# A Mamba layer and a quantised FFN on 8 cores: gates, softplus halves and turns moved among the slots of the scan

### What does this kernel compute?

```python
x = x + attn(layernorm(x))          # x: (4, 512, 512)
x = x + ffn(layernorm(x))           # 4-bit weights, dequantised by groups

def attn(h):                        # D_IN = 1024, N = 16, R = 32
    x, gate = split(h @ W_in.T)
    x = silu(causal_conv4(x) + conv_b)
    ts, Bm, Cm = (rms(t) for t in split(x @ W_x.T))
    dt = softplus(ts @ W_dt.T + b_dt)
    A = -exp(A_log)
    for t in range(512):
        state = state * exp(dt[t] * A) + (dt[t] * x[t]) * Bm[t]
        y[t] = (state * Cm[t]).sum(over N)
    y = (y + x * D) * silu(gate)
    return y @ W_out.T
```

### Which lines change?

The gates 4 to 7 of `g` are multiplied in slots 4, 8, 12 and 16 (before: 4 and 5 ahead of the slots, 6 and 7 in slots 8 and 12), and Silu runs on four tiles each in slots 2 and 18 (before: six in slot 3, two in slot 26). The last two sums of the softplus are done in halves, history first, and the history gain follows the first half. TensorE does the arguments and the group's sum before the carry's turn; ScalarE copies the carry's transpose a slot earlier. Products with zeros are added into `yp` in slots 4k + 1, and two matmuls whose output nobody reads stand ahead of the slots. The tail sums of VectorE move ahead of the weighting and the read product. The clearing of padded tiles is spread over four slots from 26.

```diff
-    CATCH_UP, BLANK_SLOT, PAD_SLOT = NG4 + 1, 14, GROUPS - 5
+    CATCH_UP, BLANK_SLOT, PAD_SLOT = NG4 + 1, 18, GROUPS - 6
-    LATE_GATES, GATE_TILES = DT - 2, (4, 5)
+    LATE_GATES, GATE_TILES = 4, range(3, 7)
+    SILU_SLOTS = (2, 18)
-        gate_p = [bank[3], bank[1], bank[2], bank[6], bank[6], bank[6], bank[7], bank[7]]
+        gate_p = [bank[3], bank[1], bank[2], bank[6], *[bank[7]] * 4]
...
-        def softplus_end(engine, d):
+        def softplus_end(engine, d, part):
...
-            engine.tensor_tensor(grown, grown, less_one[:, :], ALU.subtract).then_inc(sum_step, 1)
+            engine.wait_ge(sum_step, n)
+            engine.tensor_tensor(grown, grown, less_one[:, SPLIT[part]], ALU.subtract).then_inc(sum_step, 1)
             engine.wait_ge(soft_done, LN * d)
-            engine.wait_ge(sum_step, 2 * d)
-            engine.tensor_tensor(grown, grown, ln_one[:, :], ALU.add).then_inc(dt_done, 1)
+            engine.wait_ge(sum_step, n + 1)
+            engine.tensor_tensor(grown, grown, ln_one[:, SPLIT[part]], ALU.add).then_inc((dth_done, dt_done)[part], 1)
+        def softplus_rest(engine, d):
+
+            softplus_end(engine, d, 0)
+            history_gain(engine, d)
+            softplus_end(engine, d, 1)
...
+                def keep_busy(n):
+
+                    for _ in range(n):
+                        pe.matmul(bank[6], ident[:, :], u[:, 0, :], start=True, stop=True)
+
+                def keep_warm(n):
+
+                    for _ in range(n):
+                        pe.matmul(yp, ident[:, :], no_state[:, 0:1].broadcast_to([P, OWN]), start=False, stop=False)
...
                 dt_product(2)
-                gate(4)
-                gate(5)
+                pe.wait_ge(tdtu_done, 2)
+                keep_busy(2)
                 for s in range(1, GROUPS + 1):
-                    for d in at_slot(s, 1):
-                        if d:
-                            turn_carry(d)
                     for h in UNITS_AT.get(s, ()):
                         arguments(h)
                     if 0 <= s - 1 < GROUPS:
                         sum_group(s - 1)
+                    for d in at_slot(s, 1):
+                        if d:
+                            turn_carry(d)
                     if s == 2:
                         turn_gain(2)
                     for d in at_slot(s, LEAD_TURN):
                         if d >= 3:
                             turn_gain(d)
+                            keep_warm(3)
                     for d in at_slot(s, LEAD_DT - 1):
                         if d in GATE_TILES:
-                            gate(d + 2)
+                            gate(d + 1)
                     for d in at_slot(s, 2):
                         if d:
-                            contract(d)
+                            contract(d, 0)
+                            contract(d, 1)
...
                 for s in range(GROUPS):
+                    for h in UNITS_AT.get(s, ()):
+                        exponentials(h)
                     for d in at_slot(s, 1):
                         if d:
-                            copy_carry_t(d)
                             copy_carry(d)
-                    for h in UNITS_AT.get(s, ()):
-                        exponentials(h)
+                    if s < GROUPS - 1:
+                        decays(s + 1)
                     if s == 0:
-                        decays(1)
                         softplus_parts(2)
-                        gate_raw(4)
-                        gate_raw(5)
...
-                    if s == NG4 - 1:
-                        silu_gates(0, LATE_GATES)
-                    if s == NG4:
-                        softplus_parts(3)
...
-                    if s == GROUPS - 6:
-                        silu_gates(LATE_GATES, DT)
+                    if s in SILU_SLOTS:
+                        first = LATE_GATES * SILU_SLOTS.index(s)
+                        silu_gates(first, first + LATE_GATES)
                     for d in at_slot(s, 2):
                         if d:
                             skip_diagonal(d)
+                            copy_carry_t(d)
                     for d in at_slot(s, LEAD_DT):
-                        if d >= 4:
+                        if d >= 3:
                             softplus_parts(d)
...
                     scan_group(s)
+                    for d in at_slot(s, LEAD_TURN):
+                        if d >= 3:
+                            tail_sums(d)
                     mine = UNITS_AT.get(s, ())
                     for h in mine[:1]:
                         weighted(h)
...
-                    for d in at_slot(s, LEAD_TURN):
-                        if d >= 3:
-                            tail_sums(d)
...
+                    late_carry = s > 0 and s % NG4 == NG4 - 1
-                    if 0 <= s + 1 < GROUPS:
+                    if 0 <= s + 1 < GROUPS and not late_carry:
                         enter(s + 1)
                     if 0 <= s + 2 < GROUPS:
                         drive(s + 2)
+                    if s + 1 < GROUPS and late_carry:
+                        enter(s + 1)
...
-                    if s == NG4:
-                        softplus_begin(pool, 3)
-                    if s == NG4 + 1:
-                        softplus_end(pool, 3)
-                        history_gain(pool, 3)
                     for d in at_slot(s, LEAD_DT):
-                        if d >= 4:
+                        if d >= 3:
                             softplus_begin(pool, d)
                     for d in at_slot(s, LEAD_DT - 1):
-                        if d >= 4:
-                            softplus_end(pool, d)
-                            history_gain(pool, d)
+                        if d >= 3:
+                            softplus_rest(pool, d)
```

More of the change, by code:

```diff
@@ L148, in build @@
     ABS, RELU, EXP, ONE_PLUS, MINUS, LN = 1, 2, 3, 4, 5, 6
+    SPLIT = (slice(0, HIST + 1), slice(HIST + 1, L))
     ABS_H, RELU_H, EXP_H, ABS_O, LN_H, EXP_O, RELU_O, LN_O = range(1, 9)
@@ L273, in build @@
         tp_b, rinv_p = bank[3], bank[4][0:SF, :]
-        gate_p = [bank[3], bank[1], bank[2], bank[6], bank[6], bank[6], bank[7], bank[7]]
+        gate_p = [bank[3], bank[1], bank[2], bank[6], *[bank[7]] * 4]
         state = [pair[:, :] for pair in pairs[0:2]]
         args_p = pairs[2][:, :]
-        tp_dtu = [(bank[6] if d == 1 else bank[7])[:, 0:HIST] for d in range(DT)]
+        tp_dtu = [bank[6][:, 0:HIST] if d == 1 else bank[7][:, P:P + HIST] for d in range(DT)]
         dtp = [bank[5] if d == 1 else bank[7] for d in range(DT)]
         dtp_first = (bank[7][:, 0:HIST + 1], bank[6][:, 0:OWN - 1])
-        yp, carry_tp, carry_p = bank[6][:, 0:OWN], bank[7][:, 0:P], bank[7][:, P:P + NS]
+        yp, carry_tp, carry_p = bank[6][:, 0:OWN], bank[7][:, 0:P], bank[7][:, 3 * P:3 * P + NS]
         op = (bank[4], bank[5])
@@ L304, in build @@
             sem(n) for n in ("u_done", "uhi_done", "ulo_done", "wx_used"))
+        dth_done = sem("dth_done")
         first_soft, first_step, less_made = sem("first_soft"), sem("first_step"), sem("less_made")
@@ L352, in softplus_begin @@
             engine.tensor_tensor(grown, grown, expo[:, :], ALU.add).then_inc(sum_step, 1)
-        def softplus_end(engine, d):
-            grown = dt[:, d % 3, :]
+        def softplus_end(engine, d, part):
+            grown, n = dt[:, d % 3, SPLIT[part]], 3 * (d - 1) + 1 + part
             if d == 1:
@@ L360, in softplus_end @@
                 engine.wait_ge(soft_done, LN * (d - 1) + MINUS)
-            engine.wait_ge(sum_step, 2 * (d - 1) + 1)
-            engine.tensor_tensor(grown, grown, less_one[:, :], ALU.subtract).then_inc(sum_step, 1)
+            engine.wait_ge(sum_step, n)
+            engine.tensor_tensor(grown, grown, less_one[:, SPLIT[part]], ALU.subtract).then_inc(sum_step, 1)
             engine.wait_ge(soft_done, LN * d)
-            engine.wait_ge(sum_step, 2 * d)
-            engine.tensor_tensor(grown, grown, ln_one[:, :], ALU.add).then_inc(dt_done, 1)
+            engine.wait_ge(sum_step, n + 1)
+            engine.tensor_tensor(grown, grown, ln_one[:, SPLIT[part]], ALU.add).then_inc((dth_done, dt_done)[part], 1)
         def history_gain(engine, d):
-            engine.wait_ge(*((dt_done, d + 1) if d else (first_step, ALL_H)))
+            engine.wait_ge(*((dth_done, d) if d else (first_step, ALL_H)))
             if d >= 2:
@@ L617, in gate @@
                         pe.wait_ge(first_soft, RELU_O)
[L618 to L621, removed]
                     else:
-                        pe.wait_ge(soft_done, LN * (GATE_TILES[m - 6] - 1) + RELU)
+                        pe.wait_ge(soft_done, LN * (GATE_TILES[m - LATE_GATES] - 1) + RELU)
                     for k in range(KH):
@@ L668, in turn_gain @@
                     elif d in GATE_TILES:
-                        pe.wait_ge(g_raw, d + 3)
+                        pe.wait_ge(g_raw, d + 2)
                     else:
@@ L697, in arguments, with contract @@
```

(85 more changed lines are left out.)

### What did one profiled run look like?

How to read it: one execution, slowest core, us unless ns; L and a number is a source line. 1 busy time by engine, 2 the same in 40 slices (tenths; PEclk the granted TensorE clock), 3 DMA queues, 4 the chain that set the end, 5 groups by cost and what they waited for, 6 DMA issues and landing times.

```text
span 336.4 us, 4851 instructions; the slowest of 8 cores (330.7 to 336.4 us)
## 1 busy us (share of the span) xinstructions
PE 290.0 (86%) x1635; PEld 196.2 (58%) x1635; DVE 261.8 (78%) x320; ACT 199.0 (59%) x409; POOL 201.5 (60%) x182
## 2 busy tenths in 40 slices
PE   6899989899592899799895989859999689999995
PEld 2487645445450466456453545537665578888893
DVE  4799988674855789869859889897986877988832
ACT  3677567765579369649458497657932543534430
POOL 1587561754853826927939669861702369887950
PEclk9999999759896599689699797998999589999999
DMA  6926212993000000000000000000035424365101
GB/s 157 219 71 199 86 47 65 261 335 134 1 0 0 2 1 1 2 0 2 0 0 2 1 0 3 0 0 2 11 109 155 138 64 115 90 179 154 48 2 62
DMA packets 12320, 22.87 MB, mean 68 GB/s; under 512 B 2413, under 2 KB 3925, under 8 KB 12168
## 3 DMA queue, kind: packets, MB, share of 16 engines
q1 hardware_dynamic: 12296, 22.57, 23.6%
HBM read 21.60 MB, written 0.96 MB: 67 GB/s over the span
## 4 chain that ended last, share of the span: by engine, by line
PE 48%; DVE 21%; ACT 13%; issue 11%; POOL 3%; DMA 2%; SPq 1%; DVEq 0%; ACTq 0%; POOLq 0%
PE bank L731 11%; PE bank L695 6%; PE bank L709 6%; PE bank L51 4%; PE bank L52 4%; PE bank L53 4%; PE bank L741 4%; DVE prod L1297 3%; DVE bank L1287 3%; DVE xc L1198 3%; ACT bank L1012 2%; PE bank L625 2%; DMA wraw<-w_in 2%; ACT bank L999 2%; PE bank L763 2%
## 5 line engine op out<-in xcount | busy, mean ns | idle before, releaser
L1488 POOL TENSOR_TENSOR gain<-dtu_o,bb 128x1024 f32<-128x1024 f32 x32 | 76.1, 2378 | 2.9 <-DVE bank L1287 2.7
L1287 DVE TENSOR_TENSOR_SCAN bank<-bank,gain 128x1024 f32<-128x1024 f32 x32 | 73.2, 2288 | 4.0 <-ACT bank L1012 2.5
L731 PE MATMUL bank<-prod,ident 128*128 128x256 f32 x256 | 72.1, 431 | 2.0 <-DVE prod L1297 2.0
L731 PEld LDWEIGHTS bank<-prod,ident 128*128 128x128 f32 x256 | 53.0, 214 | 27.6 <-issue 12.2
L1274 DVE TENSOR_TENSOR e_hist<-bank,dtu_t 128x1024 f32<-128x1024 f32 x32 | 39.1, 1221 | 33.0 <-ACT bank L999 32.6
L695 PE MATMUL bank<-a_diag,tail_dt 32*128 32x512 f32 x128 | 41.0, 737 | 16.4 <-DVE e_hist L1274 12.9
L1012 ACT ACTIVATE bank<-dt,a_neg 128x255 f32<-128x255 f32 x128 | 53.0, 463 | 0.0
L999 ACT ACTIVATE bank<-bank 128x1024 f32<-128x1024 f32 x32 | 32.3, 1010 | 23.7 <-PE bank L695 23.7
L1297 DVE TENSOR_TENSOR prod<-bank,cc 128x1024 f32<-128x1024 f32 x32 | 38.9, 1216 | 0.6
L1541 POOL TENSOR_TENSOR wg_lo<-q,wg_hi 128x512 fp32r<-128x512 f32 (+1 forms) x14 | 17.0, 1226 | 23.0 <-ACT wg_hi L1119 22.9
L1497 POOL TENSOR_TENSOR gain<-gain,carry 128x4 f32<-128x4 f32 x32 | 7.2, 225 | 33.5 <-ACT carry L1024 32.6
(11 more groups left out here) (199 smaller groups left out, 598.7 us busy)
## 6 DMA issues: line engine op xcount, KB each, us to landing
wraw<-w_in SPq DMA_DIRECT2D x16, 256.0 KB, 4.8
q<-qw_gu SPq DMA_DIRECT2D x12, 256.0 KB, 4.0
bb<-bc_scratch SPq DMA_DIRECT2D x4, 512.0 KB, 8.8
cc<-bc_scratch SPq DMA_DIRECT2D x4, 512.0 KB, 13.3
wo<-w_out SPq DMA_DIRECT2D x1, 2048.0 KB, 19.3
q_late<-qw_gu SPq DMA_DIRECT2D x8, 256.0 KB, 3.7
q_late<-qw_d SPq DMA_DIRECT2D x6, 256.0 KB, 4.1
x_raw<-x SPq DMA_DIRECT2D x4, 256.0 KB, 5.9
```

The lines of the kernel that those rows point to most:

```text
L731: last = pe.matmul(yp, ident[:, :], prod[:, s % RP, n, :], start=False, stop=(g4 == NG4 - 1 and n == 3))
L1287: dve.tensor_tensor_scan(state[s % 2], state[s % 2], gain[:, s % RG].rearrange("p n t -> p (n t)"), 0.0, ALU.mult, ALU.add).then_inc(h_don ...
L1488: pool.tensor_tensor(gain[:, s % RG], dtu_o[:, d % 2:d % 2 + 1, :].broadcast_to([P, 4, OWN]), bb[:, 4 * g4:4 * g4 + 4, :], ALU.mult).then_ ...
```

### How fast was the old version?

| | before |
|---|---|
| time, median of 3 | 340.48 us (336.39 to 341.85) |
| profiled execution, its own time | 338.22 us |
| span of the slowest core | 336.4 us |
| TensorE busy in the span | 290.0 us (86%) |
| VectorE busy | 261.8 us (78%) |
| ScalarE busy | 199.0 us (59%) |
| GpSimd busy | 201.5 us (60%) |
| chain that ended last | PE 48%, DVE 21%, ACT 13%, issue 11%, POOL 3% |

### What happened to the run time?

New time over old: 0.9564, so faster.

| | before | after |
|---|---|---|
| time, median | 340.2 us (336.39 to 341.85) | 324.28 us (323.3 to 325.13) |
| ratio, 95% interval | | 0.9564 [0.9511, 0.9616] |
| profiled execution / its span | 338.22 / 336.4 us | 324.48 / 322.3 us |
| span, median of the 8 cores | 335.5 us | 317.8 us |
| granted TensorE clock, whole span, range of cores | 0.902 to 0.917 | 0.939 to 0.957 |

The change made the kernel 4.4% faster. The times of the experiments leave out two executions in which the cores of one die show a lower granted clock than those of the other: one of 354.21 us with the softplus sums whole, and one of 340.67 us with the turn moved alone, which is the one profiled.

The account below looks back on a forecast made before the run. VectorE, 18.9 us a tile, was taken as busiest but idle behind ScalarE's exponentials. 7.4 us of waits back, less 0.5 for Silu, plus 1 for the clock: 7.9 us off 340.5, so 332.5 us, range 326 to 340.

Parts of the forecast that it names:

- The waits on the chain: Intervals between carry copies of successive tiles: shorter chain to the exponentials gives back 4, 1.7 and 1.7 us, together 7.4 us.
- Later tiles run near VectorE's own pace.: Tiles after the three long intervals: already near VectorE's 18.9 us a tile, with no gain counted for them.
- The reason for the waits in tiles 2 and 3: Exponentials wait for TensorE's late argument products; moving gates, turn, softplus and tail sums gives 1.7 us in each interval.
- Filler products: Keep-busy products on TensorE: should fall into waits and raise the granted clock somewhat, a gain of 1 us.
- The later Silu: Second Silu in slot 18: two table loads take 2.6 us of ScalarE, charged 0.5 us because it has slack.
- The strongest way to the other side: Zero products and four gates ahead of the contraction, plus slot 18's table loads, eat up the gain: about 343 us.

### Why was the prediction too small?

Forecast were 332.5 us with a range from 326 to 340 us; the kernel took 324.28 us. The direction held, the size did not: of 340.2 us, 15.9 went and not 7.9.

The main cause of the outcome is the order of the work on the chain that feeds ScalarE's exponentials, above all in the first two of the eight channel tiles of the scan: their length, as the mean of the cores, fell from 29.1 + 29.4 to 22.4 + 26.6 us (21.5 + 24.8 us without any filler products), and with gates, carry's turn and softplus put back together it was 28.8 + 30.3 us again and the kernel took 333.3 us. A second cause, in the four middle tiles (2 to 5), is TensorE's granted clock, which fell after waits that the change fills or shortens: before, those tiles took 21.6, 22.4, 22.1 and 21.8 us, and with nothing but three products with zeros per tile added to the kernel before they took 20.7 us each and the kernel 333.4 us.

- **The waits on the chain, sized at 4 + 1.7 + 1.7 = 7.4 us.** This is the step that failed: the term was mis-sized. Its three intervals, between successive copies of the turned carry, were those of tiles 1, 2 and 3, and for these the sum was near: 2.7 + 1.5 + 2.3 = 6.5 us. Tile 0, which lies ahead of the first of these copies, was left out, and it gave the most, 6.8 us. There two gate products and the copy between them stood 5.9 us long between two argument products; the two fillers in their place take 3.5 us. The prediction counted the loss of these gates in its first interval, which is tile 1, though they lie ahead of it.
- **"Later tiles run near VectorE's own pace."** This step failed for tiles 4 and 5: 22.1 and 21.8 us before, 21.5 and 20.4 after, 2.0 us more that the sum did not hold. The reason was in the trace: where a core's granted clock over the tile was 1.00, a middle tile of the kernel before took 20.2 to 20.4 us, and where it was 0.85 or 0.86, 23.3 to 23.7 us. At 0.92 it took 21.9 us, and 20.2 us in tile 5 of three cores. The prediction rested on the chain of one core.
- **The reason for the waits in tiles 2 and 3.** The exponentials did wait for late arguments, but what made these late there was the half-speed stretch after TensorE's waits, and not the places of the gates and the turn: with the zero products and the old order these tiles took 20.7 us. The order gave less there: at a granted clock of 1.00 tile 2 took 20.4 us before and 19.8 us in the changed kernel without fillers. The Trainium skill, page "TensorE: Matmul & The Clock Gate", section "HAM oscillation — how this bites in real kernels", tells of a kernel whose TensorE waits for data between pieces of work and starts each piece at the low rate. The trace agrees in part: behind two waits of about 1 us each, eight products that sum a group took 3.78 us on one core of the kernel before, but 1.99 us behind waits of the same length on another core, at a granted clock of 1.00, its level of 2.4 GHz.
- **Filler products (three products with zeros per tile, and two ahead of the slots whose output nobody reads), put at 1 us of gain.** Both sides of this were missed. In the kernel before, the zero products alone bring 2.0% (ratio 0.9797). In the changed kernel they cost: without any fillers it took 320.1 us, ratio 0.9416 to before, against 0.9564 with them. In the new order without them, tiles 2 and 3 took 20.5 or 20.7 us where the granted clock was 0.92, and 19.6 or 19.8 us at 1.00, so a fall there is shallower than the 0.85 of before and costs about 1 us and no longer 3; in tile 2 the clock was 1.00 on seven of the eight cores without any filler, so the order by itself mostly keeps it up there. And they did not simply fall into waits: the three products stand on the chain of waits with 1.3 or 1.4 us in each of five tiles.
- **The later Silu, charged 0.5 us.** This was about right: tile 4 took 21.5 us with Silu in slot 18, and 20.7 us when Silu was put back to slot 26, which also took one gate's products out of this tile.
- **The strongest way to the other side, 343 us.** It said that the zero products and the table loads would hold up the chain until the gain was eaten up. This did not come: the zero products do lie on the chain, but tiles 2 and 3 take 20.1 us with them and took 21.6 and 22.4 us before.

The parts do not add up. Put back one at a time, gates and Silu cost 4.0 us, the carry's turn 7.6 us, softplus halves and tail sums 4.1 us; all at once they cost 9.0 us, and the turn moved alone in the kernel before made that 1.0% slower. The tiles show where the difference lies. In tile 0 the costs nearly add up (2.0 + 2.4 + 2.9 = 7.3 us, and 6.5 us together). In tile 1 they do not (4.2 + 2.1 + 0.2 = 6.5 us, and 3.7 us together), and the 3.4 us that the turn costs in tiles 4 and 5 is gone when the other two are put back with it (20.7 us each). Why is not shown. Of the 1.0% a part lies in tile 6, which took 20.5 or 20.6 us on every core with the turn moved alone and 17.3 to 18.9 us before.

In tile 0 the order alone is worth the gain: on cores whose granted clock over the tile was 0.77 it took 29.8 or 29.9 us before, and 21.8 to 22.2 us in the changed kernel without fillers. With the fillers the clock still counts there: 23.3 us at 0.78 and 21.3 us at 0.92. In tile 1 the clock rose together with the change of order, from 0.74 to 0.77 before to 0.87 or 0.88 after, and their shares of its 2.7 us stay open.

### What carries over to other kernels?

Cut the span into the loop's periods, on all cores, before sizing a change: the first period and the cores that differ hold what an average over the loop and one core's chain hide. Where a matmul engine's short waits bring its clock down, there are two cures, filling the waits and reordering the work so that they are short and no longer on the path; here the second alone brought 5.8%, the first alone 2.0%, and both together 4.4%. So test the fillers again, by themselves, once the order has changed: the 324.3 us of the change become 320.1 us without them.

### What did the hardware show?

The same program at the same place in the loop ran its TensorE products at two speeds on two cores of one execution of the kernel before: 1.13 + 1.99 + 1.95 us on core 7 and 2.08 + 3.78 + 2.36 us on core 6, after waits of the same length to 0.02 us (1.14 and 0.94, 1.12 and 0.95 us). In the kernel before, single tiles of the middle four took 20.2 to 20.4 us or 21.9 to 23.7 us, and which tiles these were differed from core to core; with the zero products every one took 20.7 us. That whether a wait of this length brings the clock down depends on more than its length is what these rows show; on what it depends, they do not.
